# Graph network kernel on one core: sums by source with the operands of the matmul exchanged

**Trace summary.** One profiled execution on the slowest core, in us unless ns is written; L12 is line 12 of the kernel. 1 busy time (PEld: TensorE's weight loads), 2 busy tenths in 40 slices (PEclk: granted clock), 3 DMA queues, 4 the chain that ended last, 5 costly groups with the idle time before them and its releaser, 6 DMA issues.

```text
span 7329.5 us, 126454 instructions
## 1 busy us (share of the span) xinstructions
PE 4395.7 (60%) x23195; PEld 3976.5 (54%) x23196; DVE 3200.1 (44%) x15355; ACT 1354.1 (18%) x4288; POOL 5207.1 (71%) x5767
## 2 busy tenths in 40 slices
PE   3666666666666666666666679999633333333334
PEld 2555555555555555555555579899533333333334
DVE  5444444444444444444444466666422222222223
ACT  2222222222222222222222234443100000000000
POOL 1777777777777777777777766666277777777774
PEclk8767677676676676776776785555555555555555
DMA  4222222222222221212121223333111111111111
GB/s 149 42 45 43 43 43 42 43 42 43 42 42 42 43 42 42 42 42 43 41 42 42 41 42 72 71 71 71 18 14 14 14 14 14 14 14 14 14 14 18
DMA packets 1109383, 290.37 MB, mean 40 GB/s; under 512 B 992782, under 2 KB 1058701, under 8 KB 1108518
## 3 DMA queue, kind: packets, MB, share of 16 engines
q1 hardware_dynamic: 954950, 91.76, 10.2%
q0 software_dynamic: 153824, 183.68, 9.5%
q10 hardware_dynamic: 384, 12.94, 0.5%
HBM read 223.49 MB, written 82.32 MB: 42 GB/s over the span
## 4 chain that ended last, share of the span: by engine, by line
POOL 58%; issue 26%; DVE 6%; PE 5%; DVEq 2%; DMA 1%; SPq 1%; ACT 0%; POOLq 0%; ACTq 0%
POOL records L620 21%; POOL ring L674 19%; POOL ring L610 18%; DVE acc L1236 3%; PE bank L1042 1%; DVEq L330 1%; DVE ohd L1305 1%; DVE oht L1305 1%; SPq L369 1%; PE bank L1012 1%; DVEq L1236 1%; PE bank L987 1%; PE bank L921 0%; DMA ring<-h_rows,didx 0%; PE bank L922 0%
## 5 line engine op out<-in xcount | busy, mean ns | idle before, releaser
L620 POOL DMA_INDIRECT records<-rec,pos x1664 | 1658.6, 997 | 553.0 <-issue 534.1
L674 POOL DMA_INDIRECT ring<-h_rows,didx x1568 | 1495.7, 954 | 605.1 <-issue 475.0
L610 POOL DMA_INDIRECT ring<-t_rows,sidx x1568 | 1523.1, 971 | 483.2 <-issue 473.1
L921 PE MATMUL bank<-ring,ident 128*128 x3328 | 1092.5, 431 | 1272.5 <-DMA ring<-t_rows,sidx 1267.0
L921 PEld LDWEIGHTS bank<-ring,ident 128*128 128x128 f32 x3328 | 867.6, 320 | 1327.7 <-issue 1327.5
L1042 PE MATMUL bank<-ring,ohd 128*128 x1664 | 376.1, 402 | 1321.2 <-DMA ring<-h_rows,didx 1321.2
L1042 PEld LDWEIGHTS bank<-ring,ohd 128*128 128x128 f32 x1664 | 362.9, 330 | 1334.0 <-issue 1334.0
L1245 DVE TENSOR_TENSOR prod<-bank,q_row 128x392 f32<-128x392 f32 x416 | 235.7, 567 | 1924.0 <-PE bank L937 1923.8
L922 PE MATMUL bank<-w,cmb 113*128 113x128 f32 x3328 | 1020.9, 409 | 0.0
L1236 DVE TENSOR_TENSOR acc<-acc,bank 128x65 f32 x3328 | 732.7, 220 | 513.0 <-issue 237.0
L1236 DVE TENSOR_TENSOR xs<-xs,bank 128x32 f32 x1664 | 304.2, 183 | 1430.2 <-PE bank L1042 1418.1
(11 more groups left out here) (209 smaller groups left out, 6469.5 us busy)
## 6 DMA issues: line engine op xcount, KB each, us to landing
ring<-records SPq DMA_DIRECT2D x104, 536.0 KB, 4.2
rec_i<-by_d_sd SPq DMA_DIRECT2D x1664, 1.0 KB
cmb<-by_d_ea SPq DMA_DIRECT2D x1664, 8.0 KB
records<-rec,pos POOLq DMA_INDIRECT x1664
ring<-t_rows,sidx POOLq DMA_INDIRECT x1568
ring<-h_rows,didx POOLq DMA_INDIRECT x1568, 2.3
by_d_ea<-in_ea ACTq DMA_DIRECT2D x8, 1579.0 KB, 25.5
t_rows<-cmb SPq DMA_DIRECT2D x26, 256.0 KB, 2.2
```

What stands on the lines that cost most here:

```text
L610: nc.gpsimd.indirect_dma_start(out=ring[:, m * W + r * U + u, :], out_offset=None, in_=t2_rows, in_offset=bass.IndirectOffsetOnAxis(ap=sid ...
L620: nc.gpsimd.indirect_dma_start(out=records, out_offset=bass.IndirectOffsetOnAxis(ap=pos[:, r, u:u + 1].bitcast(U32), axis=0), in_=rec[:, r ...
L674: nc.gpsimd.indirect_dma_start(out=h2g[:, w * W + t, :], out_offset=None, in_=h2_rows, in_offset=bass.IndirectOffsetOnAxis(ap=didx[:, k, t ...
L921: nc.tensor.matmul(p, ident[:, :], ring[:, bass.ds(at[u], 1), :].rearrange("p a c -> p (a c)"), start=True, stop=False)
```

**Starting point.**

| | before |
|---|---|
| device time, median of 3 (lowest to highest) | 7309.42 us (7296.86 to 7309.44) |
| profiled execution: its time, span | 7331.14 us, 7329.5 us |
| granted TensorE clock, mean of the span; in the stage of the sums by source | 0.631; 0.50 |
| sums by source, first PE instruction to the last | 4373.05 to 5165.6 us: 793 us |
| node part, first transpose to the last output add | about 5173 to 5258 us: 85 us |
| index arithmetic of VectorE between the two | 5167.49 to 5172.88 us |
| mean duration of a weight load of the sums (128x128); of a transpose (128x65) | 330 and 332 ns; 233 ns |
| ScalarE: the four copies of a round; idle for register loads ahead of them | 0.79 us; 0.42 us |
| ScalarE: accT from PSUM, 65x512 | 594 ns |
| from issue to landing: the load of a window (536 KB); a store of 256 KB | 4.2 us; 2.2 us |
| GpSimd one-hot; VectorE one-hot, 128x128 | 615 ns; 317 ns |

**Computes.**

```python
def gnn(x, src, dst, edge_attr, ...):                  # 12500 nodes x 32, 200000 edges sorted by dst, 16 attributes
    h = relu(layernorm(x))
    fwd = concat([h[dst], h[src], edge_attr]); bwd = concat([h[src], h[dst], edge_attr])
    flow = mlp(concat([fwd, bwd]))                      # relu(. @ Wf1 + bf1) @ Wf2 + bf2, hidden width 64
    total = segment_sum(flow, concat([dst, src]))       # fwd is summed by destination, bwd by source
    x = x + mlp(total)                                  # relu(. @ Wn1 + bn1) @ Wn2 + bn2
    h = relu(layernorm(x))
    return x + segment_sum(h[dst], src)
```

**Patch.** The records become the stationary operand and the one-hot the moving one, so that a slot's product is 65x128 (transposed) instead of 128x65. These sums have their own accumulator `srcT` [65, blocks, 128], in the space of the ring, zeroed half by VectorE and half by GpSimd; `acc` keeps the sums by destination alone. In the node part PE transposes `acc` as before, but ScalarE stages it, and VectorE adds the transposed `acc` in PSUM and `srcT` into `accT` (ScalarE only copied it before). One load of 16 slots by SyncE becomes 16 loads of one slot (34 KB), rounds 0 and 1 by SyncE's queue and rounds 2 and 3 by ScalarE's; each finds its address in the schedule, so that slots lie in fixed places and PE and ScalarE need no registers for them. There are two window buffers instead of four, in the space of `h3`, freed round by round. ScalarE copies a round's indices in one instruction instead of four.

```diff
--- before.py
+++ after.py
@@ -52,6 +52,7 @@
 EA_PARTS = 8
 H3 = 3 * D
 SW = 4
+SC = 2
 TW = -(-(-(-E // P)) // W)
 RING = 16
 RG = 8 * W
@@ -161,8 +162,12 @@
         acc_flat = acc[:, :, :].rearrange("p b c -> p (b c)")
         jrow = sb("jrow", [NB, J])[:, :]
 
-        srec = [rest[:, w * W * REC:(w + 1) * W * REC].rearrange("p (t c) -> p t c", c=REC) for w in range(SW)]
-        at_ = SW * W * REC
+        h3_flat = h3[:, :, :].rearrange("p b c -> p (b c)").bitcast(F32)
+        srec = [h3_flat[:, w * W * REC:(w + 1) * W * REC].rearrange("p (t c) -> p t c", c=REC) for w in range(SC)]
+        srcT = ring_flat[0:ACC, 0:NBP * P].rearrange("p (b n) -> p b n", n=P)
+        lnt2 = h3_flat[:, 0:LN_].rearrange("p (b f) -> p b f", f=D)
+        at_ = NBP * P - 2 * LN_
+        assert SC * W * REC <= NBP * H3 // 2 and LN_ <= NBP * H3 // 2
         accs = rest[:, at_:at_ + 2 * U * ACC].rearrange("p (k u c) -> p k u c", k=2, u=U)
         at_ += 2 * U * ACC
         accT = rest[0:ACC, at_:at_ + 2 * U * P].rearrange("p (k n) -> p k n", k=2)
...
...
@@ -299,11 +302,11 @@
         pre_ready, relu_ready, sum_ready, acc_done = sem("pre_ready"), sem("relu_ready"), sem("sum_ready"), sem("acc_done")
         pool_tick, act_tick, pe_tick, dve_tick = sem("pool_tick"), sem("act_tick"), sem("pe_tick"), sem("dve_tick")
         dve_d = sem("dve_d")
-        ld_srec = sems("ld_srec", SW)
+        ld_srec = [sems(f"ld_srec{r}_", SC) for r in range(R)]
         src_row_copied = sem("src_row_copied")
         src_rows_ready, phot_ready = sem("src_rows_ready"), sem("phot_ready")
         pair_ready, soh_ready, ssum_ready, dve_s = sem("pair_ready"), sem("soh_ready"), sem("ssum_ready"), sem("dve_s")
-        accs_ready, accT_ps, accT_ready = sem("accs_ready"), sem("accT_ps"), sem("accT_ready")
+        accs_ready, accT_ps, accT_ready, srcT_zeroed = sem("accs_ready"), sem("accT_ps"), sem("accT_ready"), sem("srcT_zeroed")
         wf2T_ps, wf2T_ready, wflow_ps, wflow_ready = sem("wf2T_ps"), sem("wf2T_ready"), sem("wflow_ps"), sem("wflow_ready")
         node_ps, node_ready = sem("node_ps"), sem("node_ready")
         outp_ps, x1_done, dve_n = sem("outp_ps"), sem("x1_done"), sem("dve_n")
@@ -417,14 +420,14 @@
             sp.wait_ge(tail_written, 32)
 
             def load_records(i, first, last):
-                for w in range(SW):
-                    at = nc.values_load_multi_w_load_instructions(
-                        window[0:1, bass.ds(i * SW + w, 1)], engines=[sp.engine], min_val=0, max_val=EP - W * P,
-                        skip_runtime_bounds_check_because="the schedule clamps it to this range")[1][0]
-                    if not first:
-                        sp.wait_ge(ssum_ready, (i * SW + w + 1) * R - SW * R)
-                    sp.dma_start(srec[w], records[bass.ds(at, W * P), :].rearrange("(t p) c -> p t c", p=P)).then_inc(ld_srec[w], 16)
-            rounds_of(sp, NI // SW, load_records)
+                for w in range(SC):
+                    for r in range(R // 2):
+                        at = four(sp, e0[0], (i * SC + w) * W + r * U, EP - W * P)
+                        if not first:
+                            sp.wait_ge(ssum_ready, (i * SC + w) * R + r + 1 - SC * R)
+                        for u in range(U):
+                            sp.dma_start(srec[w][:, r * U + u, :], records[bass.ds(at[u], P), :]).then_inc(ld_srec[r][w], 16)
+            rounds_of(sp, NI // SC, load_records)
 
             sp.wait_ge(h2_ready, 1)
             sp.dma_start(h2_rows.rearrange("(b p) f -> p b f", p=P), h[:, :, :]).then_inc(h2_written, 16)
@@ -638,22 +641,23 @@
 
             pool.wait_ge(pre_ready, NI * R)
             pool.wait_ge(sum_ready, NI * R)
+            nc.gpsimd.memset(srcT[:, NBP // 2:NBP, :], 0.0).then_inc(srcT_zeroed, 1)
 
             def src_one_hots(i, first, last):
-                for w in range(SW):
-                    pool.wait_ge(src_rows_ready, i * SW + w + 1)
+                for w in range(SC):
+                    pool.wait_ge(src_rows_ready, i * SC + w + 1)
                     pool.sem_inc(pool_tick, 1)
-                    nc.gpsimd.tensor_copy(src_row[:, w, :], pairs[:, bass.ds((i * SW + w) * W, W), 0]).then_inc(src_row_copied, 1)
-                    pool.wait_ge(src_row_copied, i * SW + w + 1)
+                    nc.gpsimd.tensor_copy(src_row[:, w, :], pairs[:, bass.ds((i * SC + w) * W, W), 0]).then_inc(src_row_copied, 1)
+                    pool.wait_ge(src_row_copied, i * SC + w + 1)
                     pool.sem_inc(pool_tick, 1)
                     for r in range(R):
                         if not (first and w == 0):
-                            pool.wait_ge(ssum_ready, (i * SW + w) * R + r + 1 - R)
+                            pool.wait_ge(ssum_ready, (i * SC + w) * R + r + 1 - R)
                             pool.sem_inc(pool_tick, 1)
                         for u in POOL_HOT:
                             ins = nc.gpsimd.tensor_scalar(s_oh[r][:, u, :], iota128[:, :], src_row[:, w, r * U + u:r * U + u + 1], None, ALU.is_equal)
                         ins.then_inc(phot_ready, 1)
-            rounds_of(pool, NI // SW, src_one_hots)
+            rounds_of(pool, NI // SC, src_one_hots)
 
             pool.wait_ge(h2_written, 16)
 
@@ -773,25 +777,53 @@
             rounds(act, edges)
 
 
+            for r in range(R):
+                act.wait_ge(sct[r], 16 * U * NI)
+            act.wait_ge(tail_written, 32)
+            act.wait_ge(sched_done, 2)
+
+            def load_records(i, w, first):
+                for r in range(R // 2, R):
+                    at = four(act, e0[0], (i * SC + w) * W + r * U, EP - W * P)
+                    if not first:
+                        act.wait_ge(ssum_ready, (i * SC + w) * R + r + 1 - SC * R)
+                        act.sem_inc(act_tick, 1)
+                    for u in range(U):
+                        act.dma_start(srec[w][:, r * U + u, :], records[bass.ds(at[u], P), :]).then_inc(ld_srec[r][w], 16)
+
             def record_indices(i, first, last):
-                for w in range(SW):
-                    act.wait_ge(ld_srec[w], 16 * (i + 1))
+                for w in range(SC):
+                    for r in range(R):
+                        act.wait_ge(ld_srec[r][w], 16 * U * (i + 1))
+                        act.sem_inc(act_tick, 1)
+                        nc.scalar.copy(pairs[:, bass.ds((i * SC + w) * W + r * U, U), :],
+                                       srec[w][:, r * U:(r + 1) * U, HID + 1:REC].bitcast(I32)).then_inc(pair_ready, 1)
+                    if w > 0:
+                        if not last:
+                            load_records(i + 1, w - 1, False)
+                    elif not first:
+                        load_records(i, SC - 1, False)
+            for w in range(SC):
+                load_records(0, w, True)
+            rounds_of(act, NI // SC, record_indices)
+
+
+            act.wait_ge(acc_done, NI * R)
+
+            def stage_sums(i, k, first):
+                if not first:
+                    act.wait_ge(accT_ps, i * 2 + k - 1)
                     act.sem_inc(act_tick, 1)
-                    for r in range(R):
-                        j0 = (i * SW + w) * W + r * U
-                        at = four(act, e0[0], j0, W - 1)
-                        for u in range(U):
-                            ins = nc.scalar.copy(pairs[:, bass.ds(j0 + u, 1), :].rearrange("p a k -> p (a k)"),
-                                                 srec[w][:, bass.ds(at[u], 1), HID + 1:REC].bitcast(I32).rearrange("p a k -> p (a k)"))
-                        ins.then_inc(pair_ready, 1)
-            rounds_of(act, NI // SW, record_indices)
-
+                nc.scalar.activation(accs[:, k, :, :], acc[:, bass.ds((i * 2 + k) * U, U), :], ACT.Copy).then_inc(accs_ready, 1)
+            for k in range(2):
+                stage_sums(0, k, True)
 
             def nodes(i, first, last):
-                for k in range(2):
-                    act.wait_ge(accT_ps, i * 2 + k + 1)
-                    nc.scalar.activation(accT[:, k, :], pb[k][0:ACC, :], ACT.Copy).then_inc(accT_ready, 1)
+                if not last:
+                    for k in range(2):
+                        stage_sums(i + 1, k, False)
                 act.wait_ge(node_ps, i + 1)
+                act.sem_inc(act_tick, 1)
                 nc.scalar.activation(nodeT, pb[2][:, :], ACT.Relu, bias=bn1c[:, :]).then_inc(node_ready, 1)
             rounds_of(act, NG // 2, nodes)
             act.wait_ge(var2_ready, 1)
@@ -975,21 +1007,21 @@
 
 
             def sum_records(i, first, last):
-                for w in range(SW):
-                    at = window_of(pe, e0[0], (i * SW + w) * W, W - 1)
+                for w in range(SC):
                     for r in range(R):
-                        v = (i * SW + w) * R + r + 1
+                        v = (i * SC + w) * R + r + 1
+                        pe.wait_ge(ld_srec[r][w], 16 * U * (i + 1))
```

(71 more changed lines are left out.)

**Outcome.** Change in run time: +1.7%.

| | before | after |
|---|---|---|
| device time, median of 8 (lowest to highest) | 7309.35 us (7296.86 to 7310.2) | 7434.8 us (7428.38 to 7440.76) |
| ratio to before, 95% interval | | 1.0174 [1.0163, 1.0185] |
| span of the profiled execution | 7329.5 us | 7451.1 us |
| sums by source, first to last product in the `ohd` banks | 4373.0 to 5161.8: 788.8 us | 4369.9 to 5269.3: 899.4 us |
| from there to the last output add of the node part | 5263.9: 102.1 us | 5385.7: 116.4 us |

The kernel is 1.7% slower, 125 us. In the two profiled executions the last output add comes 121.8 us later (5385.7 against 5263.9 us), and the spans differ by 121.6 us: nothing of it arises behind the node part. The stage of the sums has grown by 110.6 us, the node part by 14.3 us, and the first part ended 3.1 us earlier.

The account below looks back on a forecast made before the run. ScalarE's serial load loop was taken to bound the sums by source at 8.6 us a window, 0.94 us over before, times 104: +98 us. With node part +20 and -5, 7309 became 7422 us; predicted 7420, range 7350 to 7500.

Parts of the forecast that it names:

- PE's pass gains nothing from the exchange: Sums by source: halved weight load but 128 moved rows per pass, so 0.22 us each, as before; nothing gained.
- VectorE's chain takes 7.2 us a window before: Sums by source: of 7.66 us a window VectorE waits 0.48 us for PE, its own chain taking about 7.2 us.
- VectorE's add grows by 16 x 0.063 us a window: Sums by source: adds of 128 instead of 65 elements cost 1.0 us more a window, putting VectorE at 8.2 us.
- ScalarE's loop of loads bounds the stage at 8.6 us a window: Sums by source: copies, register loads, eight issues and landing make 8.5 us, taken as 8.6; +98 us over 104 windows.
- VectorE's loop: Sums by source: the prediction names no cost for VectorE's loop having two windows an iteration instead of four.
- +20 us for the accumulator made by VectorE: Node part: VectorE makes accT on PE's path, about 1.5 us with handovers in each of 13 rounds, +20 us.
- 8 us of index arithmetic: Index computation: the shorter arithmetic gives back about 8 us.
- 3 us for zeroing: Zeroing the new accumulator srcT costs some 3 us.
- The rival, that PE is freed and the kernel gets faster (7240 us): Whole kernel: longer VectorE and ScalarE work fits into gaps, PE loses issue and one-hot waits; about 7240 us; chance of faster 0.09.

**Why the prediction was right in its time and wrong in its mechanism.**

The time was forecast at 7420 us, slower than before, and measured at 7434.8 us, against 7309.35 us before. The main cause of the 125 us is VectorE's chain of dependent adds. It was already the bound of the stage of the sums, and it got longer in two ways: by the wider add (+83 us) and by a loop of two windows instead of four (+28 us). The node part adds 14 us. That the forecast time came near is partly luck, as the steps below show.

**PE's pass gains nothing from the exchange: right at the same clock.** Weight loads of 65 columns with 128 moved rows follow each other in 0.22 us (8 in 1.72 us), as loads of 128 columns with 65 rows did (16 in 3.53 us). What the forecast did not see is that the granted clock of the stage would rise from 0.50 to about 0.79 and halve the pass for more than half of the time (8 in 0.85 us). It bought nothing in this stage: PE only waited longer for one-hots, 120.6 us for GpSimd's and 176.3 us for VectorE's in 800 us, and GpSimd waited 304.2 us for VectorE's index row. With VectorE's work held equal the stage lasted 814.0 us with PE at a clock of 0.81 (adds cut to 65 columns) and 816.6 us at 0.50 (operands put back).

**VectorE's chain takes 7.2 us a window before, because 0.48 of the 7.66 us are a wait for PE: wrong.** The 45.4 us that the profile of the kernel before puts down to PE are 23 waits in 92 windows, one for each iteration of VectorE's loop of four windows. Waits for PE of the kernels before and with the operands put back, 4450 to 5150 us (us in total, times, longest), and one of them before:

```profile
DVE acc L1236 <- PE bank L987: 45.4, 23, 2.0
DVE acc L1261 <- PE bank L1020: 86.5, 44, 2.0
```

```profile
4799.79 3.67 PE L987 MATMUL bank<-ring,ohd 128*128 x16 [0.35 <-issue]
...
4801.64 0.22 DVE L1236 TENSOR_TENSOR acc<-acc,bank 128x65 f32 x1
...
4803.85 0.23 DVE L1236 TENSOR_TENSOR acc<-acc,bank 128x65 f32 x1 [2.00 <-PE bank L987]
```

The add at 4803.85 us takes the product of the first eight of the sixteen passes, half of a row that began at 4799.79 us and lasted 3.67 us. It was there by about 4801.7 us, when VectorE was just ending the add ahead of the pause. With the same operands and a loop of two windows there are 44 such waits instead of 23. They are the ends of VectorE's iterations, and the chain filled the whole 7.66 us.

**VectorE's add grows by 16 x 0.063 us a window: the step is right, its effect somewhat smaller.** The add went from 221 to 282 ns; cut to 65 columns again it took 219 ns. The exchange costs the stage 83.7 us with the old loads (872.5 against 788.8 us) and 82.8 us with the new (899.4 against 816.6 us), 0.80 us a window instead of 1.0. Narrowing the adds alone gave 85 us back and brought the kernel to 7348 us. VectorE's pauses did not shrink: they average 1.38 us a window before and 1.39 us with the exchange and the old loads. Where the missing 0.2 us went is not shown. The Trainium skill, page "VectorE: DVE Perf Modes", section "Why PSUM operands drop a tier", allows a float32 instruction with an operand in PSUM no faster mode than one element a cycle; the trace agrees, 63 ns for 63 more elements.

**ScalarE's loop of loads bounds the stage at 8.6 us a window: wrong.** I had added up issue, landing and copies to 8.5 us, more than the 8.2 us that I gave VectorE (7.2 and 1.0 for the wider adds). Eight issues took 4.5 to 5.3 us with a wait for the buffer among them, but the landings cost little (ScalarE waited 53.9 us for data in 92 windows), and ScalarE stood idle for about 2 us a window until PE released a buffer. With six of its eight issues taken away the kernel took 7432.5 us, and the stage 900.0 us against 899.4 us. With the operands alone put back and all the new loads kept it was 7350 us.

**VectorE's loop was put at nothing.** Two buffers made the loop body two windows long. VectorE pauses 1.19 us between windows inside an iteration and 1.97 us at its end, and there are 26 more ends. With VectorE's loop alone put back to four windows the stage shrank by 28.8 us, from 899.4 to 870.6 us; with the operands put back and the loop of two kept it was 27.8 us longer than before the change. So 28 us are the loop (20 us are counted pauses, about 7 us longer windows) and 83 us are the exchange: together 111 us, which is the measured growth of 110.6 us. A window of VectorE adds up to 7.66 + 0.80 + 0.27 = 8.73 us, against 8.70 us measured. The forecast of 8.6 us came near by luck: the sum made for the load loop, which bounds nothing, happened to be about as long as VectorE's chain. Whether the whole kernel gains the 28 us is not shown: against the kernel before beside it, the one with VectorE's loop of four had a ratio of 1.0163 [1.0147, 1.0178], and the changed kernel 1.0174 [1.0163, 1.0185], 8 us apart.

**Node part, +20 us for the accumulator made by VectorE, less 8 us of index arithmetic, plus 3 us for zeroing: near in sum, +14 us, but not in its terms.** The waits of the kernel after, from 5285 to 5390 us (waited for, us in total, times, longest):

```profile
PE bank L1044 <- DVE ring L1390: 27.8, 13, 6.4
```

Twelve of these are (27.8 - 6.4) / 12 = 1.8 us each, a little over the 1.5 us assumed. Against it the clock, at 0.50 in this part before, was at times over 0.80, and four products that took 3.75 us took 2.56 us in such a round. From the first weight load of these products to the last it is 96.5 us against 83.8 us before, so that 12.7 us stand against the 20. The second index computation shrank from 5.4 to 1.0 us, 4.4 us and not 8. Nor was that a gain: from the last product in the `ohd` banks to that first weight load it is 14.8 us against 13.3 us before, as VectorE's last adds now end 8.9 us behind that product (5.7 us before). Zeroing the new sums (5.6 us on VectorE, 5.65 us on GpSimd) ran while the last records were scattered and the first were loaded, and did not delay the stage.

**The rival, that PE is freed and the kernel gets faster (7240 us), fell.** PE was freed indeed, from 93% busy to 63%, but it was not what the stage waited for.

**What to carry to other kernels.**

Where two engines stand within a few tenths of a microsecond of each other (here PE with about 7.1 us of passes in a window of 7.66 us, all of it VectorE's chain), a change that relieves one and adds to the other's serial chain costs nearly its full price on the other. Before a wait is booked as slack, look at how often it occurs and whether what it is said to wait for had not ended long before: 23 waits of 2 us in 92 windows, one for each turn of a loop of four windows, were the loop. Count in that chain also the register loads and the end of the loop's body: a shorter body has more ends, and here that was a quarter of the stage's loss. And a forecast that lands near the time is no proof of its mechanism: the two candidates, VectorE's chain at 8.2 us a window and the loads at 8.6 us, had to be told apart by taking one of them away.

**What the runs showed of the hardware.**

- In this stage the granted clock of TensorE followed the form of the product, not the share of time in which PE was busy. With one-hots of 128 columns stationary and 65 moved rows it was 0.50 throughout (1.2 GHz), with PE busy 93% (before) and 91% (new loads, operands put back). With records of 65 columns stationary and 128 moved rows it was between 0.76 and 0.85 in stretches of 200 us, so for more than half of the time at the higher level of 2.4 GHz, with PE busy 60 to 66%. The form alone does not settle it: the node part before, whose transposes have the second form too, ran at 0.50 with PE busy 96%. The Trainium skill, page "TensorE: Matmul & The Clock Gate", section "What's actually happening", says that the throttled state is the default and that activity releases it. Here the stage with the larger busy share in the profile stayed at the lower level.
- At the low clock a float32 pass takes 0.22 us for 128 stationary columns with 65 moved rows (16 in 3.53 us) and for 65 stationary columns with 128 moved rows (8 in 1.72 us) alike.
- Where the program has VectorE load sixteen registers between two windows it pauses about 1.2 us (1.19 us after the change, 1.26 us with the operands put back), and 1.97 to 2.00 us where an iteration of the loop ends as well. The profile names PE as the releaser of the long pauses although the product had been there for 2.1 us (before) and 3.8 us (after).
